# The gated block of a four-block network moved into the delta pipeline, and its results stored batch by batch

## The edit

The gated block's loop goes, and its work becomes pieces 65 to 80 of each batch in the delta pipeline, all through bank 4 (`D0`), one product at a time. Its integer weights are loaded and scaled inside the delta block. The result of each batch is stored by a transfer of its own, issued by ScalarE. Two more things change: the layer norms no longer build a diagonal matrix on GpSimd, but take the inverse roots as a broadcast operand (four matmuls against the identity); and at the start only the tap weights' loads are waited for ahead of the taps, while the first layer norm waits for no table. In the slots of the first norm the spread moves from 5 to 4, the normalising from 5 to 4, the mixer from 6 to 5.

```diff
-    SLOTS = range(PERIOD * (B - 1) + 66)
+    SLOTS = range(PERIOD * (B - 1) + 81)
...
+            def to_all_rows(bank, by):
+                for t in range(NT):
+                    last = pe.matmul(ps[:, bank, tile(t)], by[:, t:t + 1].to_broadcast([P, P]), m.ident[:], start=True,
+                                     stop=True)
+                return last
+
             def spread(b):
                 f0_read()
-                after(pe, s.diag_done, b + 1)
-                up(s.spread, pe.matmul(ps[:, F0, :], m.ones[:], diag[:], start=True, stop=True))
+                after(pe, s.root_ln, b + 1)
+                up(s.spread, to_all_rows(F0, ra))
...
+            def d_read():
+
+                after(pe, s.d_read, 2 * used.d_centre)
+                after(pe, s.d_seen, used.d_var)
+                after(pe, s.d_normal, used.d_spread)
+                after(pe, s.d_sigm, used.d_gate)
+                after(pe, s.d_silu, used.d_gate)
+                after(pe, s.d_h, used.d_up)
+                after(pe, s.d_y, used.d_down)
...
-            after(pe, s.ready_dve, 1)
             for n in SLOTS:
...
+                for b in due(n, 65):
+                    d_centre(b, 0)
+                for b in due(n, 66):
+                    d_variance(b)
+                for b in due(n, 67):
+                    d_spread(b, 0)
+                for c in range(HCH3):
+                    for b in due(n, 68 + 2 * c):
+                        d_gate(b, c)
+                    for b in due(n, 69 + 2 * c):
+                        d_up(b, c)
+                for b in due(n, 74):
+                    d_down(b)
+                for b in due(n, 75):
+                    d_centre(b, 1)
+                for b in due(n, 76):
+                    d_variance(b)
+                for b in due(n, 77):
+                    d_spread(b, 1)
...
+            def d_store(b):
+                after(act, s.d_done, b + 1)
+                act.dma_start(out[:, b * S:(b + 1) * S], x_of(b)).then_inc(s.stored.sem, 16)
+
             for n in SLOTS:
+                if n == 1:
+                    act.wait_ge(m.loaded_c, 16 * len(w.loads))
+                    act.activation(w.mix[:], w.rot[:], ACT.Sigmoid).then_inc(s.ready_act.sem, 1)
+                for b in due(n, 66):
+                    d_centred(b, 0)
+                for c in range(HCH3):
+                    for b in due(n, 69 + 2 * c):
+                        d_sigmoid(b, c)
+                for b in due(n, 75):
+                    d_copy_y(b)
+                for b in due(n, 76):
+                    d_centred(b, 1)
+                for b in due(n, 80):
+                    d_store(b)
...
             for n in SLOTS:
                 for k in range(7):
                     for b in due(n, 48 + k):
                         step(b, 2 * k + 1)
+                for i in range(2):
+                    for b in due(n, 67 + 10 * i):
+                        d_see(b, i)
+                        roots(vd, rd, td, s.d_root)
+                    for b in due(n, 68 + 10 * i):
+                        d_normal(b, i)
+                for c in range(HCH3):
+                    for b in due(n, 69 + 2 * c):
+                        d_silu(b, c)
+                    for b in due(n, 70 + 2 * c):
+                        d_hidden(b, c)
+                for b in due(n, 78):
+                    d_finish(b)
...
                 for b in due(n, 3):
-                    after(dve, s.diag_done, b)
                     roots(va, ra, ta, s.root_ln)
+                    if b == 0:
+                        make_taps()
...
+                for b in due(n, 4):
+                    normal_x(b)
+                    if b == 0:
+                        make_tables()
                 for b in due(n, 5):
-                    normal_x(b)
-                for b in due(n, 6):
                     mixer(b)
```

More of the change, by code:

```diff
@@ L124, in clear @@
             count.n = 0
[L127 to L131, removed]
 class Store:
@@ L145, in rsqrt_steps @@
         link(dve, c, dve.scalar_tensor_tensor(out=y, in0=t, scalar=1.5, in1=y, op0=ALU.add, op1=ALU.mult))
[L148 to L213, removed]
@@ L1544, in local_block, with delta_block @@
     clear(nc, [s])
-def delta_block(m, ctx, w):
+def delta_block(m, ctx, w, out):
     nc, ps = m.nc, m.ps
     sb = lambda name, shape, dt=F32: ctx.enter_context(nc.sbuf_tensor("c_" + name, shape, dt))
-    C0, I0, I1, I2, SC, F1, F0 = 0, 2, 3, 4, 5, 6, 7
+    C0, I0, I1, D0, SC, F1, F0 = 0, 2, 3, 4, 5, 6, 7
     PERIOD = 16
@@ L1555, in delta_block @@
     PAD = 2 ** (DILATIONS - 1)
-    SLOTS = range(PERIOD * (B - 1) + 66)
+    SLOTS = range(PERIOD * (B - 1) + 81)
     s = Signals(nc, ctx, "delta")
-    (s.ready_act, s.ready_dve, s.setup, s.centred, s.ln_read, s.var_done, s.var_seen, s.root_ln, s.diag_done, s.spread,
+    (s.ready_act, s.ready_dve, s.ready_taps, s.setup, s.centred, s.ln_read, s.var_done, s.var_seen, s.root_ln, s.spread,
      s.xn_done, s.conv, s.sigm, s.gated, s.cos_done, s.sin_done, s.base_done, s.rot_half, s.rot_done, s.squared,
      s.summed, s.roots_qk) = s.new(
-        "ready_act ready_dve setup centred ln_read var_done var_seen root_ln diag_done spread xn_done conv sigm gated "
+        "ready_act ready_dve ready_taps setup centred ln_read var_done var_seen root_ln spread xn_done conv sigm gated "
         "cos_done sin_done base_done rot_half rot_done squared summed roots_qk")
@@ L1574, in delta_block @@
         "f_scaled core y_done y_stat root_y yn_done y_turned x_done_c within g_rows uw_rows o_rows")
-    lnc, lnsq, diag = m.norm_buffers[0].lnc, m.norm_buffers[0].lnsq, m.norm_buffers[0].diag
+    (s.d_ready, s.d_centred, s.d_read, s.d_var, s.d_seen, s.d_root, s.d_spread, s.d_normal, s.d_gate, s.d_sigm, s.d_silu,
+     s.d_up, s.d_h, s.d_down, s.d_y, s.d_done, s.stored) = s.new(
+        "d_ready d_centred d_read d_var d_seen d_root d_spread d_normal d_gate d_sigm d_silu d_up d_h d_down d_y d_done "
+        "stored")
+    lnc, lnsq = m.norm_buffers[0].lnc, m.norm_buffers[0].lnsq
+    dlnc, dlnsq = m.norm_buffers[1].lnc, m.norm_buffers[1].lnsq
+    vd, rd, td = (sb(f"{n}d", [P, NT]) for n in ("v", "r", "t"))
+    d_xn, d_sg, d_gt, d_y, d_yn = (sb("d_" + n, [P, S]) for n in ("xn", "sg", "gt", "y", "yn"))
+    d_h = sb("d_h", [P, HCH3, S])
     xp = sb("xp", [P, 2, PAD + S])
@@ L1631, in _ @@
         def _(sp):
+            for dst, src in w.first_loads:
+                sp.dma_start(dst, src).then_inc(m.loaded_taps, 16)
             for dst, src in w.loads:
                 sp.dma_start(dst, src).then_inc(m.loaded_c, 16)
+            for dst, src in w.int_loads:
+                sp.dma_start(dst, src).then_inc(m.loaded_d, 16)
             for b in range(B):
@@ L1656, in _ @@
              used.q, used.y) = 12 * [0]
+            used.d_centre, used.d_var, used.d_spread, used.d_gate, used.d_up, used.d_down = 6 * [0]
             def f0_read():
@@ L1698, in tap @@
                     if i == 0:
+                        after(pe, s.ready_taps, 1)
                         after(pe, s.xn_done, b + 1)
@@ L1711, in mean_gamma @@
                 f0_read()
+                after(pe, s.ready_dve, 1)
                 after(pe, s.wide, b + 1)
@@ L1872, in turn_y, with d_centre, d_variance, d_spread @@
                 used.y += 1
-            after(pe, s.ready_dve, 1)
+            def d_read():
[6 more added lines that the diff above has]
+                after(pe, s.d_y, used.d_down)
+            def d_centre(b, i):
+                d_read()
+                if i == 0:
+                    after(pe, s.x_done_c, b + 1)
+                else:
+                    after(pe, s.d_y, b + 1)
+                up(s.d_centred, pe.matmul(ps[:, D0, :], m.centre[:], d_y[:] if i else x_of(b), start=True, stop=True))
+                used.d_centre += 1
+            def d_variance(b):
+                d_read()
+                for t in range(NT):
+                    last = pe.matmul(ps[:, D0, t:t + 1], dlnsq[:, tile(t)], m.mean_col[:, 0:1], start=True, stop=True)
+                up(s.d_var, last)
+                used.d_var += 1
+            def d_spread(b, i):
+                d_read()
+                after(pe, s.d_root, 2 * b + i + 1)
+                up(s.d_spread, to_all_rows(D0, rd))
+                used.d_spread += 1
+            def d_gate(b, c):
+                d_read()
+                after(pe, s.d_ready, HCH3)
+                after(pe, s.d_normal, 2 * b + 1)
+                up(s.d_gate, pe.matmul(ps[:, D0, :], w.gate[:, c * P:(c + 1) * P], d_xn[:], start=True, stop=True))
+                used.d_gate += 1
+            def d_up(b, c):
+                d_read()
+                up(s.d_up, pe.matmul(ps[:, D0, :], w.up[:, c * P:(c + 1) * P], d_xn[:], start=True, stop=True))
+                used.d_up += 1
+            def d_down(b):
+                d_read()
+                for c in range(HCH3):
```

(125 more changed lines are left out.)

88 lines of the change are left out of this document (4 added, 84 removed).

## What the kernel has to compute

```python
def _L1_attn_ref(x, ...):
    q, k, v = (short_conv(x @ W, conv) for ...)       # 4 taps, then y * sigmoid(y)
    q, k = rotary mix of q, k
    beta, gamma = sigmoid(x @ Wb), sigmoid(x @ Wgamma)
    o = delta_rule_chunkwise(q, k, v, beta, gamma)    # chunks of 32, a state carried over 16 chunks
    core = rmsnorm(o) @ Wo
    frac = rmsnorm(fractal_mixer(x))
    return core + sigmoid(x @ gate_w + gate_b) * frac

def _L1_ffn_ref(x, w_gate, w_up, w_down):             # int weights, scaled by 1/127; hidden 384
    gate = x @ wg.T
    up = x @ wu.T
    return (silu(gate) * up) @ wd.T

x = x + _layernorm(_L1_attn_ref(_layernorm(x), ...))
x = x + _layernorm(_L1_ffn_ref(_layernorm(x), ...))
```

## Baseline

| | |
|---|---|
| median of 3 runs | 2274.08 us (2264.28 to 2276.11) |
| profiled execution | 2273.81 us, span 2272.0 us |
| TensorE busy | 1764.2 us (78%) |
| TensorE weight loads | 910.5 us (40%) |
| VectorE busy | 1350.5 us (59%) |
| ScalarE busy | 942.9 us (42%) |
| GpSimd busy | 826.7 us (36%) |
| mean granted TensorE clock | 0.837 |

### One profiled run, no edit

The page is one execution under the profiler, slowest core; times in us unless marked ns, Lnnn a source line. Parts: engine busy times, 40 slices in busy tenths (PEclk is TensorE's granted clock), DMA queues, the critical chain, the costliest instruction groups (busy, mean ns, idle before and its releaser), DMA issues. The chain is left out here.

```text
span 2272.0 us, 46651 instructions
## 1 busy us (share of the span) xinstructions
PE 1764.2 (78%) x19002; PEld 910.5 (40%) x19002; DVE 1350.5 (59%) x2533; ACT 942.9 (42%) x1576; POOL 826.7 (36%) x952
## 2 busy tenths in 40 slices
PE   3699999885688888888888988645778777754776
PEld 1122222222245555555555555223455554542332
DVE  3787777822477777776777774234345645433443
ACT  0377777871246555555555555111122121211221
POOL 2111222101355555545445553005645556540000
PEclk9799999995799999999999999766565665555887
DMA  6222222200101111111111100010111110110000
GB/s 179 57 57 57 57 57 57 57 2 5 26 22 32 36 34 31 27 27 27 29 30 27 43 22 6 5 43 14 25 25 26 25 25 12 26 26 12 0 0 37
DMA packets 87582, 74.19 MB, mean 33 GB/s; under 512 B 59216, under 2 KB 75856, under 8 KB 86096
## 3 DMA queue, kind: packets, MB, share of 16 engines
q1 hardware_dynamic: 87232, 69.18, 13.1%
q10 hardware_dynamic: 144, 2.10, 0.2%
HBM read 28.92 MB, written 18.87 MB: 21 GB/s over the span
## 5 line engine op out<-in xcount | busy, mean ns | idle before, releaser
L739 DVE TENSOR_REDUCE a_negm<-ps 128x2 f32<-128x1024 f32 x256 | 310.1, 1224 | 98.8 <-PE ps L339 94.5
L551 ACT ACTIVATE a_prob<-ps 128x512 f32<-128x512 f32 x512 | 279.3, 600 | 106.3 <-PE ps L359 102.6
L1351 POOL TENSOR_TENSOR b_prob<-b_prob,b_rden 128x1024 f32<-128x1024 f32 x64 | 121.5, 1898 | 230.8 <-DVE b_rden L1454 230.8
L1344 POOL TENSOR_TENSOR b_rot<-b_rot,b_swap 128x1024 f32<-128x1024 f32 x64 | 150.8, 2357 | 126.5 <-DVE b_swap L1424 126.5
L339 PE MATMUL ps<-a_kst,a_qst 48*128 48x512 bf16 x512 | 165.2, 420 | 28.9 <-DMA a_kst<-a_spill 16.3
L359 PE MATMUL ps<-a_qst,a_kst 51*128 51x512 bf16 x512 | 167.5, 396 | 14.6 <-ACT a_prob L551 9.7
L1417 DVE TENSOR_TENSOR b_rot<-ps,b_direct 128x1024 f32<-128x1024 f32 x64 | 78.4, 1225 | 161.3 <-ACT b_sq L1212 160.8
L1705 PE MATMUL ps<-c_w_taps,c_xp 128*128 128x384 f32 (+1 forms) x256 | 166.5, 768 | 5.6 <-DVE c_xp L2141 5.1
L383 PE MATMUL ps<-a_prob,a_va 128*32 128x512 f32 x1024 | 141.4, 625 | 1.9
L1256 ACT ACTIVATE b_pT<-ps 128x1024 f32<-128x1024 f32 x64 | 65.6, 1024 | 159.7 <-PE ps L1031 159.7
L2099 POOL TENSOR_TENSOR c_rank<-c_own_a,c_own_u 128x126 f32<-128x126 f32 (+22 forms) x248 | 99.3, 401 | 81.2 <-DMA c_own_a<-c_a_rows 64.0
(11 more groups left out here) (325 smaller groups left out, 3785.0 us busy)
## 6 DMA issues: line engine op xcount, KB each, us to landing
b_past<-b_v SPq DMA_DIRECT2D x16, 512.0 KB, 4.3
a_spill<-a_parts SPq DMA_DIRECT2D x48, 128.0 KB, 2.4
a_qst<-a_spill SPq DMA_DIRECT2D x32, 192.0 KB, 3.6
a_kst<-a_spill SPq DMA_DIRECT2D x32, 192.0 KB, 4.6
b_past<-b_v SPq DMA_DIRECT2D x16, 384.0 KB, 5.7
c_own_a<-c_a_rows SPq DMA_DIRECT2D x16, 256.0 KB, 4.1
a_spill<-a_parts SPq DMA_DIRECT2D x16, 192.0 KB, 2.8
a_spill<-a_parts SPq DMA_DIRECT2D x48, 64.0 KB, 2.1
```

The costliest lines, as they stand in the source:

```text
L551: act.activation(prob[:, q % 3, 2 * (i % 2) + a, :], ps[:, EX + a, :], ACT.Exp).then_inc(s.exp_done.sem, 1)
L739: up(s.maxed, dve.tensor_reduce(negm[:, b % 2, u % NT, :, u // NT], ps[:, lo:lo + 2, :], AX.X, ALU.max, negate=True))
L1344: up(s.added, pool.tensor_tensor(rot[:, n % RING, :], rot[:, n % RING, :], swap[:], ALU.add))
L1351: up(s.weighted, pool.tensor_tensor(part, part, rden[:, n % 2, :].unsqueeze(2).to_broadcast([P, H1, P]), ALU.mult))
```

## Forecast, written ahead of the run

TensorE, busy 79 of 100 us at clock 0.60 in the delta pipeline, was taken as nearest its limit. Terms: 2274 - 192 + 75 + 52 - 11 = 2198, put at 2205 us for uncounted coupling; range 2165 to 2250.

## Measured

Change in run time: -3.6%.

The changed kernel takes 2192.66 us (median of 4 runs, 2186.77 to 2196.55), beside 2275.1 us for the kernel before on the same chips: a ratio of 0.9638, 95% interval 0.959 to 0.9686. It is faster, by 3.6%. The forecast was 2205 us, range 2165 to 2250.

The account below looks back on a forecast made before the run.

Parts of the forecast that it names:

- The removed stretch: Behind the delta pipeline's last write of x: four pairs of batches in the gated loop and one store, 192 us taken out.
- the last batch: At the end, its gated block runs alone: TensorE 28 us, VectorE 11, ScalarE 5, hand-overs and store 8, so 52 us.
- What the pipeline pays: Gated work inside the delta pipeline: 36 us beside a full pipeline plus 39 us in the drain, 75 us in all.
- Full pipeline, 9 us a batch forecast: Four batches beside a full delta pipeline: 9 us each, 36 us in all.
- half of 22 us a batch: In the delta pipeline: half of each batch's added 22 us falls into idle time or is paid by a rising clock.
- Last three intervals, 13 us a batch forecast: Three batches in the drain, TensorE busy 11.60 of 20 us at clock 0.50: 13 us each, 39 us in all.
- The way to the other side: Delta pipeline: clock stays low, nothing of 30 us a batch hides, 210 us growth, about 2333 us; slower by over 0.5%: 0.07.
- The start: At the front, ahead of the first taps: with the norm beside the loads, about 11 us of the wait go.
- The 7 us that the prediction added for coupling of the engines: Within a slot: uncounted coupling of the engines, for which the sum of 2198 us was put at 2205.

## Afterwards

### Why the prediction was right, and where its split was wrong

**The main cause.** The kernel is 3.6% faster because the gated block no longer runs behind the delta pipeline. Before, 193.0 us passed from the pipeline's last write of x to the end; now 51.2 us do, the gated block of the last batch and one small store. Against these 141.8 us stand 78.3 us by which the pipeline's seven intervals grew. The start adds 18.8 us. With the gated block left out altogether the kernel took 2065.67 us, so folded in it costs 2192.66 - 2065.67 = 127.0 us, where it had cost about 190 behind the pipeline. By the traces these are 28.3 us in the four intervals of the full pipeline, 52.9 in the last three and 45.4 behind the last write of x.

**The removed stretch and the last batch: right.** The prediction took 192 us away, all that lay behind the delta pipeline, and gave 52 back for the last batch alone, made of 28 us of TensorE, 11 of VectorE, 5 of ScalarE and 8 of hand-overs and store. The trace has 51.2 us, with TensorE busy 28.04, VectorE 10.58 and ScalarE 4.56 us. A chain through one bank at the low clock adds up from the durations of its parts: the clock of that stretch is 0.54, and one product takes 2.08 us instead of 1.18. Timeline of the changed kernel, one of the three gate and up rounds of the last batch:

```profile
2145.11 2.08 PE L1857 MATMUL ps<-c_d_xn,c_w_gate 128*128 128x512 f32 x2 [0.84 <-DVE c_d_xn L2358]
2147.23 0.60 ACT L2043 ACTIVATE c_d_sg<-ps 128x512 f32<-128x512 f32 x1 [9.45 <-PE ps L1857]
2147.86 0.69 DVE L2368 TENSOR_TENSOR c_d_gt<-c_d_sg,ps 128x512 f32<-128x512 f32 x1 [2.80 <-ACT c_d_sg L2043]
...
2148.69 2.05 PE L1862 MATMUL ps<-c_d_xn,c_w_up 128*128 128x512 f32 x2 [1.50 <-DVE c_d_gt L2368]
2150.77 0.69 DVE L2375 TENSOR_TENSOR c_d_h<-c_d_gt,ps 128x512 f32<-128x512 f32 x1 [2.23 <-PE ps L1862]
```

Each engine's idle time ends with the one before it: 6.4 us from one gate product to the next (2151.52 us), 4.1 of them TensorE's.

**What the pipeline pays: right in sum, wrong in its split.** The forecast was 36 us for the four intervals of the full pipeline and 39 for the last three, 75 in all. Measured: 21.2 and 57.2 us, 78.3 in all. Two terms were mis-sized and the errors cancelled, so that the sum fits is luck. The split depends on the kernel compared with: against a kernel that has the new norms and the new start but no gated block, the same pieces cost 28.3 and 52.9 us, 81.2 in all. The last three intervals are under-priced either way.

- *Full pipeline, 9 us a batch forecast, 5.3 measured (7.1 against the kernel without a gated block).* The prediction let idle time, or a rising clock, pay half of 22 us a batch. The clock does pay most of the long products: its mean there rose from 0.63 to 0.81. With the eleven products a batch cut to 32 of their 512 columns and all else kept, the clock fell to 0.70, and the four intervals took 282.7 us instead of 279.5. Group by group, the full products took TensorE 50.9 us and the short ones 20.8, but TensorE's work outside the gated block took 184.2 and 211.3 us: of the 30.1 us asked, 27.1 came back. The median matmul of the taps, which the change leaves alone, took 590 ns instead of 847, and 847 again with the short products. With TensorE's products alone, without waits or readers, the clock was 0.84 and the cost 10.9 us over the kernel without a gated block. With the waits and the short products it was 31.5 us, so what is left to pay in the full pipeline looks like hand-overs and small products; the two do not add up there (42.4 against 28.3 us). The Trainium skill, page "TensorE: Matmul & The Clock Gate", Part 1 (The HAM clock gate), says of the two clock levels that "the default state is throttled, and activity releases the throttle". By that rule added work can raise the clock, and the traces here agree, with 0.67 without the products and 0.84 with them.
- *Last three intervals, 13 us a batch forecast, 19.1 measured (17.6 against the kernel without a gated block).* The step that failed is the assumption that half of the added work would fall into TensorE's idle time. TensorE had been idle 55 of 123 us, and the clock only reached 0.65, yet 57.2 of 59.0 us of added busy time were paid. Against the kernel without a gated block the full pieces cost 52.9 us, TensorE's products alone 23.1, and the waits with short products 30.9; the two parts add up to 54.0. Products that wait for nothing ran 25 us in idle time there. A gated product has to wait for its piece's VectorE or ScalarE work, and what stands behind it in TensorE's order waits with it. TensorE's two longest such waits in these intervals of the changed kernel (waiting line, releaser: us in total, times, longest us), for the gate's VectorE product and for the gated norm's inverse root:

```profile
PE ps L1862 <- DVE c_d_gt L2368: 11.9, 6, 3.9
...
PE ps L1628 <- DVE c_rd L2172: 8.4, 6, 2.5
```

With the waits for the other gated pieces they make some 25 of the 54 us in which TensorE is idle there. So the added work did use idle time, but it brought nearly as much of its own: TensorE is idle 54 us there, as it was 55 us before.

**The way to the other side.** The prediction's strongest rival left the clock low, hid nothing of 30 us a batch, and had the pipeline grow by 210 us. The clock rose, to a mean of 0.81 in the full pipeline, and the pipeline grew by 78.3 us.

**The start: right in kind, 11 us forecast, 18.8 measured.** The prediction counted only the layer norm that now runs beside the loads. Before, tap weights, tables and norm stood in line behind the last load; now the norm runs beside the loads, the tap weights wait only for their own, and the tables are built while TensorE does taps. With the old waits put back and all else kept, the kernel took 2211.84 us, 19.2 more, with 29.3 us from first load to first taps. The 7 us that the prediction added for coupling of the engines, on top of its sum of 2198, were not worked out from anything, and no run shows them.

**Where in a slot the added VectorE work stands.** Moving the gated norm's inverse root, 2.4 us, from between the two scan steps to behind them made each interval of the full pipeline 1.5 to 3.1 us longer, 10.1 us of the 18.4 by which the kernel became slower (2211.04 us): the wait went to the spread that needs the root, and the spread lost its overlap with the root of the next norm. TensorE stood idle 3.89 us before that spread, with the scan products of the next slot queued behind it. The Trainium skill, page "PSUM — Partial Sum Buffer", section "Engine vs sequencer instructions", calls the queues of ScalarE, VectorE and GpSimd "strict FIFO". The timeline agrees for VectorE: the moved root's operations ran from 1910.53 us, behind the write of `c_state` at 1910.42, in the order in which the kernel issues them.

**What stays open.** How much of the 30.9 us that waits cost in the last three intervals is the short products, weight loads, variances and spreads that this kernel kept, and how much pure waiting, was not separated: TensorE was still 33.7 us busier there than without a gated block. For the full pipeline no run shows what the interval would be with the full products at the lower clock. The new spread of the norms was never run by itself, and why the kernel without a gated block has shorter first and fourth intervals than the kernel before is not known. The comparison by parts rests on one execution each.

### What to carry to other kernels

This is one kernel; the advice goes as far as its numbers do. A serial stage behind a pipeline is worth folding in when the fold costs less in the pipeline (here 78.3 us) than it saves behind it (141.8 us, with only the last batch's chain left at the end). Price that chain piece by piece, at the clock that a lone chain gets (0.54 here). In the full part of the pipeline, ask whether the added TensorE work lifts the granted clock before adding up its time. In the part that runs empty, be ready to pay added work with dependencies nearly in full (57.2 of 59.0 us here), even where the engine looks half idle. A set-up that everything waits for can be cut into what the first pieces need and what they don't; here that gain, 18.8 us, reached the end.

### What was not expected of the hardware

With 480 of 512 columns of each of eleven products a batch taken away, TensorE was nearly as busy as before (225.6 and 229.1 us over four intervals). Two things made it so. The granted clock fell from 0.81 to 0.70, and the rest of TensorE's work took 211.3 us instead of 184.2. And a product of 32 columns is not 1/16 of one of 512: a gate matmul took 314 ns instead of 773 on average. A busy share of TensorE means little without the clock beside it.
